# A graph network on one core: degree work during the first feed-forward, the second list of edges turned ahead of its norm, the edge network's hidden copies two chunks ahead, and norms transposed row by row

## The diff under test

Six edits. (1) The sum of rows of C1 (the degrees), the root, the scaling of C1 by it, and the diagonals of both matrices are done by VectorE after the gates of the first feed-forward, while that runs; ScalarE takes the root between the first and the second group of four hidden tiles. (2) C2 is transposed right after the messages, ahead of norm 1, in seven PSUM fills of up to four 125 x 125 blocks that ScalarE copies out; VectorE adds the diagonal to C2T afterwards. (3) After the feed-forward only the scaled first matrix is transposed, and all five copies are ScalarE's; the root of norm 2 stands between the third and the fourth of them. (4) In all eight norms TensorE waits for one row tile at a time, and transposes both halves of it. (5) In the edge network hT has three buffers instead of two; the transpose and the copy of chunk k + 2 stand where those of k + 1 stood, and the loops on TensorE and ScalarE are unrolled. (6) The attention's mask and two memsets are done by VectorE in the first graph convolution.

```diff
...
@@ -166,7 +167,7 @@
         w2h = big[0:32, 0, 1028:1285].bitcast(BF16).rearrange("p (a b) -> p a b", a=2)
         w2m = big[0:32, 0, 1285:1542].bitcast(BF16).rearrange("p (a b) -> p a b", a=2)
         w2s = big[0:32, 0, 1600:1857].bitcast(BF16).rearrange("p (a b) -> p a b", a=2)
-        hT = sb("hT", [128, 2, 500], BF16)
+        hT = sb("hT", [128, 3, 500], BF16)
         w1by = XT[:, 0, 0:512].bitcast(BF16).rearrange("p (q c) -> p q c", q=4)
         fn1 = sb("fn1", [128, 2, 32])
         w2by = sb("w2by", [128, 4, 257], BF16)
@@ -476,9 +477,11 @@
             s.activation(EX, EX, ACT.Exp).then_inc(S["edge_exp"], 1)
 
 
-            def edge_hT(k, b):
+            def edge_hT(k, b, c):
                 act.wait_ge(S["hT_psum"], k + 1)
-                s.copy(hT[:, b, :], PS[:, b, 0:500]).then_inc(S["hT_sb"], 1)
+                if k >= 3:
+                    act.wait_ge(S["fe_psum"], 4 * k - 8)
+                s.copy(hT[:, c, :], PS[:, b, 0:500]).then_inc(S["hT_sb"], 1)
 
             def edge_relu(k, b, q, first):
                 if not first:
@@ -492,23 +495,19 @@
                 act.wait_ge(S["fn1_psum"], k + 1)
                 s.copy(FT, PS[:, 6, 0:500]).then_inc(S["fn1_copied"], 1)
 
-            def loop_a(k, b, first, last):
-                edge_relu(k, b, 0, first)
-                edge_relu(k, b, 1, first)
-                edge_relu(k, b, 2, first)
-                if not (first and b == 0):
-                    fn1_copy(k - 1, first)
+            def loop_a(k):
+                b, first = k % 2, k < 2
+                for q in range(3):
+                    edge_relu(k, b, q, first)
+                if k >= 1:
+                    fn1_copy(k - 1, k < 2)
                 edge_relu(k, b, 3, first)
-                if not last:
-                    edge_hT(k + 1, 1 - b)
-            edge_hT(0, 0)
-            loop_a(0, 0, True, False)
-            loop_a(1, 1, True, False)
-            with act.Fori(1, 4) as i:
-                loop_a(2 * i, 0, False, False)
-                loop_a(2 * i + 1, 1, False, False)
-            loop_a(8, 0, False, False)
-            loop_a(9, 1, False, True)
+                if k + 2 < 10:
+                    edge_hT(k + 2, b, (k + 2) % 3)
+            edge_hT(0, 0, 0)
+            edge_hT(1, 1, 1)
+            for k in range(10):
+                loop_a(k)
             fn1_copy(9, False)
 
 
@@ -542,7 +541,7 @@
                     act.wait_ge(S["gr_psum"], done + e + 1)
                     s.copy(blocks(grow[:, e, :]), wide(6)).then_inc(S["gr_act"], 1)
 
-            def hidden(n, func):
+            def hidden(n, func, between=None):
                 base, T = FFN_BASE[n], FFN_TILES[n]
 
                 def body(i, first):
@@ -559,23 +558,36 @@
                         s.activation(blocks(hid[:, u % 2, :]), wide(2 * (u % 2)), func,
                                      bias=cols[:, ds(COL_FFN[n] + 4 * i + u, 1)]).then_inc(S["h_sb"], 1)
                 body(0, True)
+                if between:
+                    between()
                 with act.Fori(1, T // 4) as i:
                     body(i, False)
 
+            for g in range(7):
+                act.wait_ge(S["ct_psum"], g + 1)
+                n = 500 if g < 6 else 125
+                s.copy(flat_C2T[:, 500 * g:500 * g + n], PS[0:P, 5 + g % 3, 0:n]).then_inc(S["ct_sb"], 1)
             act.wait_ge(S["rest_in"], 80)
             layernorm(1)
-            hidden(0, ACT.Relu)
-
-
-            act.wait_ge(S["deg_ready"], 1)
-            s.activation(dinv[:], dinv[:], ACT.Sqrt).then_inc(S["deg_std"], 1)
-            for i in range(0, 10, 2):
+
+            def degrees():
+                act.wait_ge(S["deg_ready"], 1)
+                s.activation(dinv[:], dinv[:], ACT.Sqrt).then_inc(S["deg_std"], 1)
+            hidden(0, ACT.Relu, degrees)
+
+
+            def turned_list(i):
                 act.wait_ge(S["bt_psum"], i + 1)
-                if i < 5:
-                    s.activation(blocks(AH[:, i, :]), wide(0, P), ACT.Copy, scale=dinv[:, i:i + 1]).then_inc(S["bt_act"], 1)
-                else:
-                    s.copy(blocks(C2T[:, i - 5, :]), wide(0, P)).then_inc(S["bt_act"], 1)
-            layernorm(2)
+                s.activation(blocks(AH[:, i, :]), wide(2 * (i % 2), P), ACT.Copy, scale=dinv[:, i:i + 1]
+                             ).then_inc(S["bt_act"], 1)
+            for i in range(3):
+                turned_list(i)
+            act.wait_ge(S["var_ready"], 3)
+            s.activation(std[:], veps[:], ACT.Sqrt).then_inc(S["std_ready"], 1)
+            for i in range(3, 5):
+                turned_list(i)
+            act.wait_ge(S["xt_psum"], 5)
+            s.copy(blocks(XT[:, 0, :]), wide(0)).then_inc(S["xt_sb"], 1)
             tps = PS[0:P, 4:7, :].rearrange("p b c -> p (b c)")
             for l in range(3):
                 act.wait_ge(S["t_ready"], l + 1)
@@ -714,11 +726,12 @@
 
             def layernorm(k):
 
-                pe.wait_ge(S["ln_rows"], J * (k + 1))
-                for h in range(2):
-                    for j in range(J):
+                for j in range(J):
+                    pe.wait_ge(S["ln_rows"], J * k + j + 1)
+                    for h in range(2):
                         ins = nc.tensor.transpose(wide(2 * h)[:, j, :], XN[:, j, h * 128:h * 128 + 128], idn)
-                    ins.then_inc(S["xt_psum"], 1)
+                        if j == J - 1:
+                            ins.then_inc(S["xt_psum"], 1)
                 pe.wait_ge(S["xt_sb"], 2 * (k + 1))
 
             def project(name, outs, done):
@@ -870,13 +883,13 @@
                              ident16[0:P, 0:P], start=True, stop=True)
                 ins.then_inc(S["hT_psum"], 1)
 
-            def edge_up(k, b, q, first):
+            def edge_up(k, b, c, q, first):
 
                 if not (first and b == 0 and q < 2):
                     pe.wait_ge(S["ef_act"], 4 * k + q - 1)
                     pe.wait_ge(S["ef_dve"], 4 * k + q - 1)
                 for h in range(2):
-                    ins = mm(PS[:, 2 + 2 * (q % 2) + h, 0:500], w1by[:, q, h * 128:h * 128 + 128], hT[:, b, :],
+                    ins = mm(PS[:, 2 + 2 * (q % 2) + h, 0:500], w1by[:, q, h * 128:h * 128 + 128], hT[:, c, :],
                              start=True, stop=True)
                 ins.then_inc(S["fe_psum"], 1)
 
@@ -904,28 +917,23 @@
 
             pe.wait_ge(S["h1_ready"], 1)
             edge_transpose(0, 0, True)
-
-            def loop_a(k, b, first, last):
+            edge_transpose(1, 1, True)
+
+            def loop_a(k):
+                b, c, first = k % 2, k % 3, k < 2
                 pe.wait_ge(S["hT_sb"], k + 1)
-                edge_up(k, b, 0, first)
-                if not first:
-                    edge_turn(k - 2, isinstance(k, int) and k == 2)
-                edge_up(k, b, 1, first)
-                if not (first and b == 0):
-                    edge_down(k - 1, 1 - b, first)
-                edge_up(k, b, 2, first)
-                if not last:
-                    edge_transpose(k + 1, 1 - b, first and b == 0)
-                edge_up(k, b, 3, first)
-            loop_a(0, 0, True, False)
-            loop_a(1, 1, True, False)
-            loop_a(2, 0, False, False)
-            loop_a(3, 1, False, False)
-            with pe.Fori(2, 4) as i:
-                loop_a(2 * i, 0, False, False)
-                loop_a(2 * i + 1, 1, False, False)
-            loop_a(8, 0, False, False)
-            loop_a(9, 1, False, True)
+                edge_up(k, b, c, 0, first)
+                if k >= 2:
+                    edge_turn(k - 2, k == 2)
+                edge_up(k, b, c, 1, first)
+                if k >= 1:
+                    edge_down(k - 1, 1 - b, k == 1)
+                edge_up(k, b, c, 2, first)
+                if k + 2 < 10:
+                    edge_transpose(k + 2, b, False)
+                edge_up(k, b, c, 3, first)
+            for k in range(10):
+                loop_a(k)
             edge_turn(8, False)
             edge_down(9, 1, False)
             edge_turn(9, False)
@@ -996,6 +1004,16 @@
                 eight(19, lambda q: range(J), True)
 
 
+            for n in range(25):
+                g, (i, j) = n // 4, divmod(n, J)
+                if n % 4 == 0 and g >= 3:
+                    pe.wait_ge(S["ct_sb"], g - 2)
+                ins = nc.tensor.transpose(PS[0:P, 5 + g % 3, (n % 4) * P:(n % 4) * P + P], C2[:, j, i * P:i * P + P], idn)
+                if n % 4 == 3 or n == 24:
+                    ins.then_inc(S["ct_psum"], 1)
+            pe.wait_ge(S["ct_sb"], 7)
+
+
             def gate_turn(n):
 
                 pe.wait_ge(S["gates_ready"], n + 1)
@@ -1102,14 +1120,12 @@
 
             pe.wait_ge(S["b_ready"], 1)
             b1 = big[0:P, 2, :].rearrange("p (j n) -> p j n", j=J)
-            for i in range(10):
-                src = b1 if i < 5 else C2
+            for i in range(J):
                 if i >= 2:
```

(54 more changed lines are left out.)

## The computation

```python
def _layernorm(x, eps=1e-05):
    m = jnp.mean(x, axis=-1, keepdims=True)
    v = jnp.var(x, axis=-1, keepdims=True)
    return (x - m) / jnp.sqrt(v + eps)
# x is (625, 256) f32, src and dst are (20000,) node numbers
x = x + _L0_gnn_ref(_layernorm(x), src, dst, ...)      # edge network over 20000 edges
x = x + _L0_ffn_ref(_layernorm(x)[None], ...)[0]       # 32 experts, top 1
x = x + _L1_gnn_ref(_layernorm(x), edge_index, ...)    # 3 graph convolutions, scaled by degree
x = x + _L1_ffn_ref(_layernorm(x)[None], ...)[0]       # second list of edges, 4 experts, top 2
x = x + _L2_gnn_ref(_layernorm(x), ...)                # 8 heads, then one
x = x + _L2_ffn_ref(_layernorm(x)[None], ...)[0]       # 8 experts, top 2
x = x + _L3_gnn_ref(_layernorm(x), edge_index, ...)
x = x + _L3_ffn_ref(_layernorm(x)[None], ...)[0]

# a graph convolution (inside L1 and L3)
loop = jnp.arange(n, dtype=edge_index.dtype)
src = jnp.concatenate([edge_index[0], loop])
dst = jnp.concatenate([edge_index[1], loop])
deg = jax.ops.segment_sum(jnp.ones_like(dst, dtype=h.dtype), dst, num_segments=n)
dinv = jnp.where(deg > 0, jax.lax.rsqrt(deg), 0.0)
norm = dinv[src] * dinv[dst]
out = jax.ops.segment_sum(h[src] * norm[:, None], dst, num_segments=n)
```

## The kernel as it stood

| | |
|---|---|
| time, median of 3 runs | 1245.63 us (1245.24 to 1247.06) |
| the profiled execution's own time | 1245.0 us |
| its span, first to last instruction | 1243.0 us |
| mean granted TensorE clock | 0.896 of full speed |
| TensorE matmul busy | 999.2 us, 80% |
| TensorE weight load busy | 697.5 us, 56% |
| VectorE busy | 654.3 us, 53% |
| ScalarE busy | 387.6 us, 31% |
| chain that ended last | TensorE 69%, VectorE 19%, ScalarE 6%, issue 3% |

### One profiled run, no edit

The page is one execution under the profiler, slowest core; times in us unless marked ns, Lnnn a source line. Parts: engine busy times, 40 slices in busy tenths (PEclk is TensorE's granted clock), DMA queues, the critical chain, the costliest instruction groups (busy, mean ns, idle before and its releaser), DMA issues.

```text
span 1243.0 us, 16481 instructions
## 1 busy us (share of the span) xinstructions
PE 999.2 (80%) x5215; PEld 697.5 (56%) x5215; DVE 654.3 (53%) x1780; ACT 387.6 (31%) x588; POOL 23.1 (2%) x40
## 2 busy tenths in 40 slices
PE   2698897996777999599488677997765399999586
PEld 2587554553335777477455545774544377776365
DVE  6778798997437777600511793114863531212360
ACT  0000786785443344111100142123763211111011
POOL 5000000000000000000000000000000000000100
PEclk9999998997998999799789688997877699999668
DMA  8000000000000000021000000220000002122001
GB/s 259 9 1 1 1 1 1 1 1 2 1 0 1 1 1 1 1 60 60 17 1 1 1 0 1 62 65 9 1 1 1 0 21 65 59 59 68 0 17 37
DMA packets 13758, 27.51 MB, mean 22 GB/s; under 512 B 1540, under 2 KB 3808, under 8 KB 13320
## 3 DMA queue, kind: packets, MB, share of 16 engines
q1 hardware_dynamic: 13704, 26.78, 7.1%
HBM read 26.13 MB, written 0.64 MB: 22 GB/s over the span
## 4 chain that ended last, share of the span: by engine, by line
PE 69%; DVE 19%; ACT 6%; issue 3%; DMA 1%; DVEq 0%; SPq 0%; ACTq 0%
PE PS L1057 13%; PE PS L1031 12%; PE PS L958 6%; PE PS L780 4%; PE PS L842 4%; PE PS L757 3%; PE PS L1120 2%; PE PS L734 2%; PE PS L728 2%; PE PS L891 2%; PE PS L1235 2%; PE PS L879 2%; PE PS L947 2%; PE PS L823 1%; PE PS L720 1%
## 5 line engine op out<-in xcount | busy, mean ns | idle before, releaser
L1031 PE MATMUL PS<-XT,wtile 128*128 128x500 f32 (+1 forms) x576 | 170.5, 441 | 0.8 <-ACT gateT_ids L706 0.8
L1057 PE MATMUL PS<-wtile,hid_all 128*125 128x256 f32 x720 | 167.6, 381 | 4.3 <-DVE hid_all L1731 3.7
L1057 PEld LDWEIGHTS PS<-wtile,hid_all 128*125 128x125 f32 x720 | 129.7, 188 | 23.2 <-DVE big L1717 4.0
L1031 PEld LDWEIGHTS PS<-XT,wtile 128*128 128x128 f32 x576 | 100.2, 196 | 74.3 <-issue 69.6
L559 ACT ACTIVATE hid_all<-PS,cols 128x625 f32<-128x625 f32 x72 | 56.1, 782 | 254.8 <-PE PS L1031 188.2
L1731 DVE TENSOR_TENSOR hid_all<-hid_all,big 128x625 f32<-128x625 f32 x48 | 38.8, 811 | 155.6 <-ACT hid_all L559 155.6
L958 PE MATMUL PS<-big 125*125 125x257 f32 x384 | 106.1, 387 | 0.0
L780 PE MATMUL PS<-hid_all 128*125 128x176 bf16 (+11 forms) x520 | 78.1, 297 | 8.1 <-DVE hid_all L1468 8.1
L720 PE MATMUL PS<-ident,XN 125*128 125x125 f32 x80 | 18.7, 420 | 80.2 <-DVE XN L1354 65.9
L780 PEld LDWEIGHTS PS<-hid_all 128*125 128x125 bf16 x520 | 65.5, 143 | 16.7 <-DVE hid_all L1468 9.2
L1571 DVE TENSOR_SCALAR big<-big,node_id 125x500 bf16<-125x500 f16 x248 | 67.9, 345 | 7.3 <-PE PS L842 6.4
(11 more groups left out here) (387 smaller groups left out, 1536.3 us busy)
## 6 DMA issues: line engine op xcount, KB each, us to landing
wtile<-in_wffn SPq DMA_DIRECT2D x72, 256.0 KB, 2.6
rows<-in_rows SPq DMA_DIRECT2D x1, 1728.5 KB, 15.8
wmat<-in_wmat SPq DMA_DIRECT2D x1, 1483.0 KB, 13.3
rows<-in_rows SPq DMA_DIRECT2D x1, 1300.0 KB, 15.2
X<-in_x SPq DMA_DIRECT2D x1, 625.0 KB
out_x<-X SPq DMA_DIRECT2D x1, 625.0 KB
wout<-in_wout SPq DMA_DIRECT2D x1, 512.0 KB, 16.8
big<-in_idxrow SPq DMA_DIRECT2D x2, 156.2 KB
```

The source lines that it names most:

```text
L1031: ins = mm(wide(2 * (u % 2))[:, c0:c1, :], wtile[:, u, h * 128:h * 128 + 128], XT[:, h, c0 * P:c1 * P], start=(h == 0), stop=(h == 1 and n ...
L1057: ins = mm(yv(j), src[:, u % 2, j * P:j * P + P], wtile[:, u, 256:512], start=first and j % 2 == 0, stop=False, skip_group_check=True)
```

## Forecast, written ahead of the run

One chain through the engines in turn was taken to bound the stretch around the first feed-forward, and mutual TensorE and ScalarE/VectorE waits the edge network; 19.5 + 9.5 + 8 = 37 us, 1245.6 to about 1209, range 1201 to 1220.

## Measured

The edit saved 3.7% of the run time.

The kernel takes 1200.04 us (median of 4 runs, 1199.65 to 1200.63) against 1245.43 us for the kernel before on the same chip: ratio 0.9633, 95% interval 0.9621 to 0.9645, or 45.4 us less.

The account below looks back on a forecast made before the run.

Parts of the forecast that it names:

- The step that failed: Edge network: hidden copy two chunks ahead ends TensorE's 14.3 us of waiting, but bank-freeing ReLUs follow; 8 us counted.
- Degrees and second list: Between first feed-forward and first projection: degree work and second list leave the chain, projection near 606.2, 19.5 us less.
- the 10.1 of the forecast: Stretch from first feed-forward's end, 596.1 us, to the first projection, forecast near 606.2; residual and norm remain.
- Row-wise norms: Seven other norms on the chain: transposes started after the first row end 1.4 us sooner; 9.5 us in all.
- Not on the chain, as forecast: Mask and memsets leave a place where VectorE waited for a TensorE row anyway; gain nothing.
- The way to the other side: First feed-forward: TensorE at half clock through half of 80 us, some 40 us more, near 1249; chance of slower 0.02.

## Afterwards

### Why the kernel is 45 us faster, and where the forecast of 37 fell short

**Main cause of the outcome.** Work of VectorE and copies of ScalarE that stood between two runs of matmuls were taken out of the chain. Two places carry 38.6 of the 45.1 us between the two profiled spans (1243.0 and 1197.9): the stretch from the end of the first feed-forward to the first graph projection fell from 29.6 to 8.1 us (21.5 gained), and the edge network, the ten chunks of the first block, from 78.55 to 61.46 us (17.1 gained).

**The step that failed: the edge network was put at 8 us and gave 17.** The forecast saw TensorE wait 14.3 us in ten pieces for ScalarE's copy of the hidden rows, and supposed that with the copy two chunks ahead the ReLUs that free the PSUM banks would take back nearly half. They take back 2.2 us in nine pieces, so 12 of the 14.3 us went. The first up matmul of the next chunk needs only the ReLUs up to the third group of the chunk before; these had ended before the copy even began. ScalarE's queue in the kernel before, in the chunk whose copy let TensorE go on at 328.53:

```profile
326.27 0.59 ACT L487 ACTIVATE big<-PS 128x500 f32<-128x500 f32 x1 [1.76 <-PE PS L879]
326.76 0.57 ACT L493 COPY big<-PS 128x500 f32<-128x500 f32 x1
327.21 0.61 ACT L487 ACTIVATE big<-PS 128x500 f32<-128x500 f32 x1
327.69 0.60 ACT L481 CAST hT<-PS 128x500 bf16<-128x500 f32 x1
```

The third group's ReLU is the first of these; a copy, the fourth group's ReLU and the hidden copy (CAST) follow it, and in the new order those overlap the next chunk's matmuls. A steady chunk fell from 6.45 us (322.08 to 328.53) to 5.03 us, and TensorE's idle time in it from 1.46 to 1.69 us down to 0.22. With the new edge network put alone into the kernel before, its stretch took 61.28 us and the kernel 1229.27 us (1248.0 without it on the same chip), so it is this part's own gain; with only the loops written out it stayed at 78.2 us.

**The second piece of the same step: the granted clock.** Stretches of the edge network, first the kernel before (302.02 to 380.57), then after (303.54 to 365.00); columns are length, busy time and instructions of PE, PEld, DVE, ACT, POOL, then granted clock (1.00 is 2.4 GHz, 0.50 is 1.2), DMA share and GB/s:

```profile
302.02:315.82 13.80, 10.50 (x44) 3.18 (x44) 5.40 (x8) 6.58 (x12) 0.00 (x0) 0.63 0.00 1
315.82:362.04 46.22, 35.14 (x252) 15.52 (x253) 19.69 (x35) 22.33 (x42) 0.00 (x0) 0.96 0.00 1
362.04:380.57 18.53, 10.12 (x65) 4.41 (x66) 9.59 (x18) 3.30 (x6) 0.00 (x0) 0.82 0.00 1
```
```profile
303.54:312.94 9.40, 8.63 (x48) 3.04 (x49) 4.82 (x8) 5.68 (x11) 0.00 (x0) 0.79 0.00 0
312.94:348.10 35.16, 33.41 (x248) 14.32 (x249) 19.71 (x36) 21.61 (x43) 0.00 (x0) 1.00 0.00 1
348.10:365.00 16.90, 8.49 (x65) 4.13 (x65) 10.02 (x19) 3.98 (x8) 0.00 (x0) 0.81 0.00 1
```

For the same 361 matmuls TensorE is busy 50.5 us instead of 55.8. So about 5 of the 17 us are matmuls no longer run at the lower level, and 12 are waiting that is gone. In the kernel before three of ten groups of down matmuls took 2.7 to 3.3 us instead of 1.82, and TensorE had stood idle 1.46 to 1.69 us in every steady chunk; with the loops written out but the wait kept it was three of ten again, and with the wait gone none. The forecast priced the wait and not what the wait did to the clock. The Trainium skill says in "TensorE: Matmul & The Clock Gate", section "What's actually happening", that "the default state is throttled, and activity releases the throttle"; the granted clock of 0.96 with the waits and 1.00 without them in the steady chunks is in line with it. No run here held the idle time fixed and changed the clock alone, so the split into 5 and 12 us is read from busy times, not tested by itself.

**Degrees and second list: right in place, 2 us small.** The degree work went into the first feed-forward and the second list ahead of norm 1. The forecast put the first projection 19.5 us nearer to the end of the feed-forward; it came 21.5 us nearer. With only the degree work moved, and both lists still transposed behind the feed-forward, the stretch was 16.3 us, so both moves pay. With the norms transposed as before and all else as after the stretch is 9.9 us, the 10.1 of the forecast; it took for granted that the queues of TensorE and ScalarE would leave nothing to row-wise transposing here, and that gave 1.75 us. ScalarE did hold the norm's transposes until 586.21 us, but they then took 1.30 us for ten, where they took 2.33 with the old order. Little of this stays: the first projection behind them took 7.44 us instead of 6.59 before and 6.18 with the old norms and all else as after.

**Row-wise norms: near the size, partly another reason.** Transposing each row tile as soon as it is normalised was put at 9.5 us, for seven norms at 1.4 each, which would be 9.8. Between the two profiles everything outside the two main places gained 6.5 us, or 8.1 without the first 300 us. Each of norms 4 and 6 gained 1.3, norm 1 a whole 1.0 since ScalarE was still copying the second list; norm 0 shows no gain, as the edge network begins 1.5 us later in the kernel after. Other stages took part of it back: the first and the third feed-forward each lost 0.7. What made up for these is the last graph layer, where the same 20 matmuls with the count matrix took 5.6 us instead of 7.65 in both kernels run with row-wise norms, and 7.60 with the old norms and all else as after. The granted clock of the stretch that begins with them was 0.77 before and with the old norms, and 0.92 after. Undoing the row-wise transposes alone cost 12 us in the medians and about 9.3 in the traces, 7.6 of it outside the stretch of norm 2.

**Not on the chain, as forecast:** the attention's mask and the memsets. In the kernel before the mask (1.78 us from 697.03) had ended when the TensorE row that VectorE needed next came, at 699.49. With mask and memsets moved but the old norms, attention and second feed-forward took 149.66 us against 149.74. The 1.0 us gained there in the kernel after came only together with row-wise norms (149.27 with those norms and the mask in its old place, 148.78 after); why, no run shows.

**The way to the other side did not come.** The rival was that TensorE, with its idle time filled, would be granted half its clock through half of the first feed-forward. That stage, with the degree work inside it, kept a granted clock of 1.00 over 74.6 us, as long as before. The 0.7 us lost there lie ahead of it, in the router's and the first up matmuls, which ran at a granted clock of 0.51 instead of 0.55. They go with the row-wise norms: router and first feed-forward took 83.6 to 83.9 us in all four kernels with the old norms, among them the one that has everything else of the change, and 84.3 and 84.4 in the two with row-wise norms, one of which does not transpose the second list ahead of them. Transposing that list in the idle time just before neither raised the clock there nor lowered it.

**What stays open:** the first 300 us, which no part of the change was expected to lengthen, end 1.5 us later in the profile after. In the six traces they take 301.5 to 303.5 us and once 309.9, so much of the scatter of total times may lie there, but no run tells why. Total times on the second chip scatter by 8 to 10 us for each kernel, so the sums of the parts close only roughly.

### What to carry to other kernels

When a copy stands between two groups of matmuls, ask what the next group's first matmul needs besides it: if that is all done earlier, taking the copy out returns most of the wait, here 12 of 14.3 us, and not half. Count the matmuls around a recurring wait at the slower clock too; here a wait of 1.4 us per chunk went with another 0.5 us per chunk in slowed matmuls. Price an overlap over the next stages as well: starting a norm's transposes 1.3 to 1.75 us sooner came with anything from a loss of 1.3 us (7.44 instead of 6.18) to a gain of 2 us (5.57 instead of 7.60) in the matmuls behind it. And look for idle engines on both sides of a chain, not only in the stage itself: the work that vanished from behind the feed-forward went partly into VectorE's idle time inside it and partly into TensorE's idle time ahead of the norm before it.

### What the runs showed of the hardware

- TensorE's granted clock fell within a stage whose idle pieces were each only 1.46 to 1.69 us long: 0.96 over 46 us with them, 1.00 over 35 us with pieces of 0.22 us, and three of ten groups of 16 matmuls at 2.7 to 3.3 us instead of 1.82.
- A 1.3 us shorter idle time ahead of the ten transposes of norm 6 (6.70 instead of 8.00 us) left those transposes at the lower level (2.34 against 2.35 us), but the matmuls that start 8.7 us after them ran at the higher one: 5.57 instead of 7.60 us for 20. It was so in both traces with row-wise norms and in none of the four without. Behind norms 1 and 5 the same order went the other way, with 0.7 us lost in each feed-forward. So a small shift can move the clock's rise onto or off the next stage.
- Writing out the loops of two engines (10 chunks), with the wait between the chunks kept, neither gained nor cost anything that could be measured: ratio 1.0 (0.9977 to 1.0024).
